# One-core convolution block on Trainium2: band normalisation, apply rounds, x1 statistics and convolution units in another order

## What was changed

On VectorE, the second half of the band is left to ScalarE in every step that has a new image; the order of the two halves of the halo copies follows. `finish(0)` moves ahead of the last four logit chunks. On TensorE one unit more stands ahead of the maximum, the sum over the maximum stands ahead of the second group of transposes, the last apply round is issued before the weight correlation, and the units behind it are dealt out anew. The statistics of x1 are made in one go, ahead of the kernel's norm and arithmetic, and their variance is spread one unit before the step ends. ScalarE takes the last x1 round before it squares the kernel. The filler matmuls of the first steps have other operands and other numbers.

```diff
--- before.py
+++ after.py
@@ -378,7 +378,7 @@
             def step(t, slot, conv=True, kern=True, first=True, ahead=True):
                 k, c = t - 1, t - 2
                 if kern:
-                    halos(k, 1 - slot, (1, 0) if conv else (0, 1))
+                    halos(k, 1 - slot, (0, 1) if first else (1, 0))
                 if conv:
                     store(c, 0)
                 if kern:
@@ -574,35 +574,35 @@
                 def idle(n):
 
                     if not conv and first:
-                        keep_warm(n)
+                        for _ in range(n):
+                            nc.tensor.matmul(conv_ps[:, 0, :], ident, const_sb[:, 0:BANK], start=True, stop=True)
 
                 if first:
                     make_logits(t, slot, 0, used=kern)
                 fill(3)
-                idle(1)
+                idle(2)
                 if first:
                     make_logits(t, slot, 1, used=kern)
-                fill(3)
-                idle(3)
+                fill(4)
+                idle(4)
                 if first:
 
                     pe.wait_ge(max_own, per(t, 1, 1))
                     nc.tensor.transpose(ps_maxT, mx2[:], ident).then_inc(max_turned, 1)
                     turn_logits(t, 0)
-                    turn_logits(t, 1)
-                fill(1)
-                if first:
                     pe.wait_ge(max_across, per(t, 1, 1))
                     nc.tensor.matmul(ps_max, const("ones", 1), gmx[:], start=True, stop=True
                                      ).then_inc(max_spread, 1)
-                fill(3)
+                    turn_logits(t, 1)
+                fill(2)
                 idle(2)
                 if first:
                     turn_logits(t, 2)
                 fill(1)
                 if first:
                     turn_logits(t, 3)
-                fill(1)
+                fill(2 if first else 5)
+                idle(1)
 
                 def make_qk():
                     if first:
@@ -657,29 +659,34 @@
                 next(applied, None)
                 next(applied, None)
                 if kern:
+                    idle(3)
                     pe.wait_ge(k_shifted, per(k, 128, 128))
                     correlate()
                 next(applied, None)
                 if kern:
                     correlate_last()
-                fill(1)
-                if kern:
+                next(applied, None)
+                if not first:
+                    fill(1)
+                if kern:
+                    idle(1)
                     correlate_weight(k)
-                next(applied, None)
-                fill(1)
-                if kern:
+                    fill(1)
                     kernel_norms(k)
-                fill(2)
-                if kern:
+                    fill(2)
+                    idle(2)
                     place_kernel(k)
-                fill(1)
+                if not kern:
+                    idle(2)
                 if first:
                     if kern:
                         pe.wait_ge(knrm_max, per(k, 1, 1))
                     column_mean(own[1][:, 0:1], ps_mean, y_own, t, y_mean)
+                fill(3)
+                idle(1)
+                if first:
+                    column_mean(spread[1][:], ps_var, y_spread, t, y_var)
                 fill(CHUNKS * K)
-                if first:
-                    column_mean(spread[1][:], ps_var, y_spread, t, y_var)
 
             run_steps(setup, step)
 
@@ -829,12 +836,11 @@
                 take_logits(1)
                 take_logits(2)
                 take_logits(3)
-                if kern:
+                if kern and not first:
                     normalise_band(k, 1 - slot)
-                for n in range(4, CHUNKS - 1):
+                finish(0)
+                for n in range(4, CHUNKS):
                     take_logits(n)
-                finish(0)
-                take_logits(CHUNKS - 1)
                 if first:
                     dve.wait_ge(logit_out, per(t, CHUNKS, CHUNKS))
                     V.tensor_reduce(mx2[:], mx[:], AX.X, ALU.max).then_inc(max_own, 1)
@@ -894,24 +900,26 @@
                                     ).then_inc(qk_scaled, 1)
                 if ahead:
                     x_stats_norm(1 - slot, range(3, XPIECES))
-                x1_stats_bn(range(0, 4))
-                finish(5)
-                if kern:
-                    kernel_norm(k)
-                x1_stats_bn(range(4, 6))
-                if kern:
-                    make_kernel(k)
-                finish(6)
-                if kern:
-                    spread_kernel(k, 1 - slot)
+                x1_stats_bn(range(0, 6))
                 if first:
 
                     y_link(x1_stats_bn(range(6, CHUNKS)))
                     own_stats(1, y_link, y_own)
+                if not first:
+                    finish(5)
+                if kern:
+                    kernel_norm(k)
+                    make_kernel(k)
+                if first:
+                    finish(5)
+                if kern:
+                    spread_kernel(k, 1 - slot)
+                if first:
                     mean_offset(1, t, y_link, y_mean, mean[1], y_spread)
+                finish(6)
+                if first:
+                    variance(1, t, y_var, y_vareps)
                 finish(7)
-                if first:
-                    variance(1, t, y_var, y_vareps)
 
             run_steps(setup, step)
 
@@ -924,12 +932,14 @@
                 act.wait_ge(setup_zero, SETUP_ZEROS)
                 A.activation(warm[:], half_power[:], ACT.Exp)
 
-            def normalise_band(b, slot):
+            def normalise_band(b, slot, halves):
 
                 act.wait_ge(x1_out, per(b, CHUNKS, CHUNKS))
                 act.wait_ge(y_neg, per(b, 1, 1))
-                A.activation(band[slot][0][0:64, :, 1:1 + W], x1[b % 3][0:64], ACT.Identity,
-                             bias=neg_mr[0:64], scale=rstd[1][0:64]).then_inc(band_own[0], 1)
+                for h in halves:
+                    own_rows = slice(64 * h, 64 * h + 64)
+                    A.activation(band[slot][h][own_rows, :, 1:1 + W], x1[b % 3][own_rows], ACT.Identity,
+                                 bias=neg_mr[own_rows], scale=rstd[1][own_rows]).then_inc(band_own[h], 1)
 
             def square_kernel(b):
                 act.wait_ge(ak_done, per(b, 1, 1))
@@ -983,7 +993,7 @@
             def step(t, slot, conv=True, kern=True, first=True, ahead=True):
                 k, c = t - 1, t - 2
                 if kern:
-                    normalise_band(k, 1 - slot)
+                    normalise_band(k, 1 - slot, (0, 1) if first else (0,))
                 if first:
 
                     act.wait_ge(max_ready, per(t, 1, 1))
@@ -1022,9 +1032,9 @@
                     A.activation(corr_sb[:], ps_corr, ACT.Copy, scale=qk_scale[:]).then_inc(corr_out, 1)
                     A.activation(corr_last_sb[:], ps_corr_last, ACT.Copy, scale=qk_scale[:]
                                  ).then_inc(corr_out, 1)
+                take_x1(3)
+                if kern:
                     square_kernel(k)
-                take_x1(3)
-                if kern:
                     spread_kernel(k, 1 - slot)
 
             run_steps(setup, step)
```

More of the change, by code:

```diff
@@ L679, in step @@
                     column_mean(own[1][:, 0:1], ps_mean, y_own, t, y_mean)
-                fill(CHUNKS * K)
+                fill(3)
+                idle(1)
                 if first:
                     column_mean(spread[1][:], ps_var, y_spread, t, y_var)
+                fill(CHUNKS * K)
             run_steps(setup, step)
@@ L896, in step @@
                     x_stats_norm(1 - slot, range(3, XPIECES))
-                x1_stats_bn(range(0, 4))
-                finish(5)
+                x1_stats_bn(range(0, 6))
+                if first:
+                    y_link(x1_stats_bn(range(6, CHUNKS)))
+                    own_stats(1, y_link, y_own)
+                if not first:
+                    finish(5)
                 if kern:
                     kernel_norm(k)
-                x1_stats_bn(range(4, 6))
-                if kern:
                     make_kernel(k)
-                finish(6)
+                if first:
+                    finish(5)
                 if kern:
@@ L907, in step @@
                 if first:
-                    y_link(x1_stats_bn(range(6, CHUNKS)))
-                    own_stats(1, y_link, y_own)
                     mean_offset(1, t, y_link, y_mean, mean[1], y_spread)
-                finish(7)
+                finish(6)
                 if first:
                     variance(1, t, y_var, y_vareps)
+                finish(7)
             run_steps(setup, step)
@@ L1024, in step @@
                                  ).then_inc(corr_out, 1)
-                    square_kernel(k)
                 take_x1(3)
                 if kern:
+                    square_kernel(k)
                     spread_kernel(k, 1 - slot)
```

## The program it belongs to

```
def att(x, w_phi, w_theta, w_g, w_mask):          # ic = 16, n = h*w/2
    phi1 = softmax(conv1x1(x, w_phi).reshape(b, -1)).reshape(b, c, n)
    g1   = softmax(conv1x1(x, w_g).reshape(b, -1)).reshape(b, c, n)
    theta = conv1x1(x, w_theta).reshape(b, c, n)
    y = (g1 @ phi1.T) @ theta
    return conv1x1(y.reshape(b, ic, h, w), w_mask)

def corr(x, w_qk, weight, temperature):
    q, k = split(conv(x, w_qk, stride 3))         # each divided by its L2 norm
    attn[i, j] = <q shifted by (i, j), k>         # 5 x 5 shifts, per channel pair
    ak = conv(attn, weight, 3 x 3); ak = ak / max(norm(ak), EPS)
    kern = weight + ak * temperature              # a 3 x 3 kernel per image
    return relu(conv(x, kern, padding 1))

x = x + att(gn(x), ...)                           # this sum is x1 below
x = x + corr(gn(x), ...)                          # gn: each channel by its mean and variance
```

## Baseline

| what | value |
|---|---|
| median of 3 runs | 566.79 us (563.89 to 566.89) |
| the profiled execution, its own time | 568.04 us |
| its span in the profile | 565.6 us |
| TensorE (PE) busy | 491.7 us, 87% of the span |
| VectorE (DVE) busy | 262.8 us, 46% |
| ScalarE (ACT) busy | 172.8 us, 31% |
| GpSimd (POOL) busy | 25.1 us, 4% |
| mean granted TensorE clock | 0.933 |
| chain that ended last | TensorE 64%, VectorE 21%, ScalarE 4%, DMA queue issue 4% |

### One profiled run, no edit

One profiled execution on the slowest core, in us unless ns is written; L12 is line 12 of the kernel. 1 busy time (PEld: TensorE's weight loads), 2 busy tenths in 40 slices (PEclk: granted clock), 3 DMA queues, 4 the chain that ended last, 5 costly groups with the idle time before them and its releaser, 6 DMA issues.

```text
span 565.6 us, 8288 instructions
## 1 busy us (share of the span) xinstructions
PE 491.7 (87%) x3364; PEld 230.6 (41%) x3364; DVE 262.8 (46%) x681; ACT 172.8 (31%) x394; POOL 25.1 (4%) x37
## 2 busy tenths in 40 slices
PE   6986887599988999889988999889988999868996
PEld 2351545234633455234632455233542455212631
DVE  6667714563647424653646515464646113610131
ACT  1044532243432334133432333143432333303000
POOL 1000001000100001000100001000100000000000
PEclk9997998699998999789998899799998899989899
DMA  9606701761357512971356602972313603282334
GB/s 246 137 0 146 153 18 49 150 147 40 103 116 167 128 48 61 220 149 38 103 107 155 150 24 80 195 157 58 105 37 75 150 21 89 70 187 59 81 75 111
DMA packets 52724, 59.48 MB, mean 105 GB/s; under 512 B 5888, under 2 KB 43216, under 8 KB 51664
## 3 DMA queue, kind: packets, MB, share of 16 engines
q1 hardware_dynamic: 52688, 58.97, 45.2%
HBM read 17.98 MB, written 16.78 MB: 61 GB/s over the span
## 4 chain that ended last, share of the span: by engine, by line
PE 64%; DVE 21%; ACT 4%; SPq 4%; issue 4%; DMA 2%; POOL 0%; POOLq 0%; DVEq 0%
PE conv_ps L415 20%; PE wide L493 11%; DVE raw L814 6%; PE wide L482 6%; PE mats L513 5%; PE mats L529 5%; DVE bn L821 4%; PE wide L546 4%; ACT raw L996 4%; PE wide L467 3%; DVE band L728 3%; SPq L362 3%; PE conv_ps L430 2%; PE cols L425 2%; PE wide L503 2%
## 5 line engine op out<-in xcount | busy, mean ns | idle before, releaser
L415 PE MATMUL conv_ps<-band,conv_w 128*64 128x512 f32 x768 | 196.9, 637 | 0.0
L706 DVE SCALAR_TENSOR_TENSOR x<-conv_ps,x 128x512 f32<-128x512 f32 x64 | 43.9, 686 | 100.2 <-PE conv_ps L415 100.0
L415 PEld LDWEIGHTS conv_ps<-band,conv_w 128*64 128x64 f32 x768 | 49.3, 141 | 86.9 <-issue 85.0
L996 ACT ACTIVATE raw<-wide,neg_max 128x512 f32<-128x512 f32 x64 | 43.1, 685 | 99.5 <-DVE neg_max L847 80.3
L493 PE MATMUL wide<-band,weight_sb 128*64 128x462 f32 (+1 forms) x192 | 59.5, 776 | 8.5 <-DMA band<-band 5.3
L1013 ACT ACTIVATE x<-wide,mean_x 128x512 f32<-128x512 f32 x64 | 39.6, 685 | 63.9 <-PE wide L546 63.9
L931 ACT ACTIVATE band<-x,neg_mr,rstd 64x4096 f32<-64x4096 f32 x8 | 30.5, 3808 | 66.0 <-DVE neg_mr L827 66.0
L814 DVE TENSOR_SCALAR_CACHE_REDUCE raw<-wide 128x512 f32<-128x512 f32 x64 | 41.3, 686 | 12.7 <-PE wide L467 12.5
L513 PE MATMUL mats<-kT,qT 128*128 128x160 f32 x224 | 35.9, 322 | 6.6 <-DMA kT<-kT_ends 6.6
L821 DVE BATCH_NORM_STATS2 bn<-x 128x6 f32<-128x512 f32 x64 | 40.0, 680 | 1.5 <-ACT x L1013 1.3
L733 DVE BATCH_NORM_STATS2 bn<-xin 128x6 f32<-128x512 f32 x64 | 38.9, 679 | 2.5 <-DMA xin<-x 2.5
(11 more groups left out here) (93 smaller groups left out, 361.0 us busy)
## 6 DMA issues: line engine op xcount, KB each, us to landing
out<-x SPq DMA_DIRECT2D x128, 128.0 KB, 2.4
band<-band SPq DMA_DIRECT2D x32, 503.8 KB, 6.2
xin<-x SPq DMA_DIRECT2D x28, 512.0 KB, 8.5
kT<-kT SPq DMA_DIRECT2D x16, 196.0 KB
kT<-kT_ends SPq DMA_DIRECT2D x16, 196.0 KB
xin<-x SPq DMA_DIRECT2D x8, 192.0 KB, 4.2
weight_sb<-weights SPq DMA_DIRECT2D x1, 816.5 KB, 7.2
xin<-x SPq DMA_DIRECT2D x4, 128.0 KB, 5.4
```

Source lines behind the costliest of these rows:

```text
L415: mm = nc.tensor.matmul(conv_ps[64 * h:64 * h + 64, c % CONV_BANKS, :], conv_w[slot][:, h, kw, :], band[slot][h][:, PPC * c:PPC * (c + 1), ...
L706: V.scalar_tensor_tensor(y, conv_ps[:, c % CONV_BANKS, :].rearrange("p (g w) -> p g w", w=W), 0.0, y, ALU.max, ALU.add).then_inc(y_out, 1)
L996: A.activation(logits[:, r, i, :, IC * h:IC * (h + 1)], turned_in[:, i], ACT.Exp, bias=neg_max[:, i:i + 1], accum_out=part[:, i, n:n + 1]) ...
```

## Forecast, written ahead of the run

Full steps were taken as bound by TensorE, busy 59.34 of 64.60 us. Removed waits and low clock less new waits gave 5.4 us a step, 32 us over six: 566.8 - 32 = 535 us, range 522 to 554 us.

## Timing with the edit

Run time went down by 8.5%.

The changed kernel takes 518.27 us (median of 4 runs, 516.63 to 518.96) against 566.73 us for the kernel before (median of 4, 563.89 to 566.89). The ratio is 0.915, 95% interval 0.9119 to 0.9181: 48.5 us less.

The account below looks back on a forecast made before the run.

Parts of the forecast that it names:

- Two waits on VectorE, both removed, 4.2 us a step: Full steps: TensorE's idle 2.07 us before the maximum and 2.13 us before the x1 statistics both go.
- Low clock worth 3.5 us a step: Full steps: matmuls slowed by low clock lose 1.7 us behind the second wait, estimated as much behind the first.
- A new wait on the kernel, 1 us: Full steps, statistics moved before the kernel's arithmetic: TensorE newly waits on the kernel, giving 1 us back.
- A new wait for the copies of the band, 1.3 us: Before the strided convolution: later band copies land about 321 us, wanted near 319.5; 1 to 1.5 us charged.
- 5.4 us a step, 32 us in six: Sum over the six full steps: 2.07 + 2.13 + 3.5 - 1 - 1.3 = 5.4 us each.
- The second step gains 1 us, the first loses 1: Opening steps: the second, without convolution, gains about 1 us; the first may lose 1 us by longer fillers.
- The last two steps keep their order: Last two steps: their order stays as before, with no gain or loss counted.
- VectorE's 2.42 us for the band held up the maximum: Before the logits' maximum: VectorE's band half delays it 2.42 us; moving it off should remove all 2.07 us idle.
- The way to slower, late copies and a low clock in the strided convolution: Strided convolution, 7.33 us: band copies 3 us late, TensorE waits, clock drops, 572 us; chance of slower 0.04.

## Review

### Why the time fell more than predicted

The kernel runs ten steps, six of them full ones with a new image and a convolution. The main cause: in each full step TensorE stood idle twice for VectorE, ahead of the maximum of the logits (2.07 us in five of the steps, 0.91 us in the first of them) and 2.13 us ahead of the statistics of x1, and behind most of these waits its granted clock fell to the lower level of 1.2 GHz for part of the work. The change removes both waits. The step t = 4, of 64.52 us, became one of 55.46 us: 4.2 us less idle time (5.26 to 1.07 us) and 4.9 us less busy time for the same work (59.26 to 54.39 us, clock 0.92 to 1.00). That idle time caused the low clock is shown by a run of the old kernel in which both waits were filled with unused matmuls: VectorE's results came as late for TensorE as ever, and four of its steps still fell from 63.6 to 64.65 us to 60.08 us, at clock 1.00. DMA traffic is ruled out, since the DMA share in the same stretches stayed at 1.12 and 1.07 there.

The Trainium skill, in "TensorE: Matmul & The Clock Gate", section "Why this matters for your kernels", advises against idle gaps between bursts of matmuls above a certain length, or the clock falls to its lower level. The traces agree with the direction. They differ in the length: waits of 2.07 and 2.13 us, which are shorter than the gaps that the section warns of, were enough here, though not in every step, and for this kernel the measurement decides.

The step that failed: of the gain of a full step the forecast gave back 2.3 us for two new waits of TensorE, 1 us on the kernel and 1.3 us for the copies of the band. In their place the trace shows 0.3 us more on the kernel and nothing more in front of the convolution that reads the band. That is 2 us a step, 12 us in six steps, of the 14.5 us that these steps gained beyond the forecast. Smaller terms were mis-sized too. Point by point:

- *Two waits on VectorE, both removed, 4.2 us a step.* Right. Neither is left in any full step.
- *Low clock worth 3.5 us a step.* About right on the average, in part by luck. TensorE's busy time fell by 4.0, 4.5, 4.9, 5.0, 3.0 and 2.1 us in the six full steps, 3.9 us in the mean. The split was wrong: I gave each wait 1.7 us of its own. Behind the second wait of the step t = 5 the clock is low (0.51) from 360.50 to 367.50 us, on into the next step, which costs about twice that; behind the first wait it stayed full in two of the six steps; and the first full step had about 2.6 us of its 4.0 from waits of the step before. With the second wait removed alone, the first stood open at 2.07 us, in most steps with clock 1.00 behind it, and such a step fell from 64.6 to 57.9 us.
- *A new wait on the kernel, 1 us.* Wrong, the first failed term. Before, TensorE already waited 0.53 us there, and it now waits 0.83 us: 0.3 us more.
- *A new wait for the copies of the band, 1.3 us.* Wrong, the second. TensorE waited 0.2 to 0.3 us for them in three of the full steps and 0.84 us in two; in the sixth it waited 0.95 us at this place, by the profile for ScalarE. The mean is 0.56 us, and before it already stood 0.53 us there, for ScalarE's exponentials. I let the landing of 6.1 us begin after all three copies were issued, at about 321 us, that is 20 us into the step. In the trace of the changed kernel the last landing is counted from 231.13 us, while its issue still runs, and ends 5.88 us later, 17.95 us into the step. ScalarE also began 0.8 us earlier (2.14 instead of 2.96 us after the first logits), as the variance is now ready sooner. The chain of waits has it (start, length, what):

```profile
228.86 1.59 SPq L340
...
231.13 5.88 DMA band<-band
237.14 7.32 PE wide L493 x24
```

- *5.4 us a step, 32 us in six.* It was 7.8 us a step, 46.5 us in six. Without the 2.3 us charged for new waits, the sum is 7.7 us.
- *The second step gains 1 us, the first loses 1.* Undersized. The second gained 4.8 us and the first part lost 2.7 us. In the second step, which has no convolution to fill with, TensorE waited 2.40 us for the kernel and then 3.14 us for the statistics, and the low clock (0.88) came on top; the forecast had no term for these waits. With the second half of the change alone (the new order of apply round and x1 statistics) it fell from 58.4 to 53.99 us, with the first half alone (band and maximum) to 57.5 us.
- *The last two steps keep their order.* Wrong, worth 1.0 us. In the ninth step three more units of the convolution now stand ahead of the strided convolution, and its wait for the band's copies fell from 5.33 to 2.72 us.
- *VectorE's 2.42 us for the band held up the maximum.* Half right. With the band put back on VectorE the changed kernel took 520.0 us instead of 518.3, and its step 56.19 us instead of 55.46; TensorE waited 1.09 us for the maximum. The unit of 1 us in front of the maximum covers half of the wait by itself.
- *The way to slower, late copies and a low clock in the strided convolution.* It did not happen: that convolution took 7.32 us, as before.

The two halves of the change, each alone on the old kernel, gave 19.1 and 30.4 us, and together with the old fillers 45.0 us, on one chip. The second half is the larger since it takes the wait on the statistics and, in most steps, all the low clock. New fillers in the first steps added nothing that is clear of the noise (518.34 us without them, 518.27 us with them).

What stays open: which of two equal waits is followed by the low clock. With the second wait filled and the first left open, four of five waits of 2.07 us were followed by it and one was not: that step took 60.08 us, and another, alike up to there, had 0.61 and took 61.76 us. I found no row of the traces that tells them apart. Why one open wait was followed by low clock in four steps of five here, but in one of five where the second half of the change stood in the fillers' place, is open too.

### What to carry to other kernels

Where a busy TensorE stands idle for about 2 us once or twice in a loop step, look at the granted clock and at the same instruction in both places: here each microsecond of wait cost about one more in slow matmuls (3.8 us less idle time and 3.9 us less busy time a full step), and taking out one of two waits removed more than its own length. Put independent units ahead of the wait first (with one unit there, moving 2.42 us of VectorE's work away as well gave only another 0.7 us a step), and make the results that TensorE waits for ahead of those that it doesn't. Charge a new wait only after placing its last releaser on the time axis of the new order, with queue and landing overlapped and with the waits that are already there.

### What the runs showed of the hardware

- A wait of 2.1 us can be enough for TensorE's clock to fall to the lower level behind it: in the six full steps of the old kernel nine of eleven waits of 2.07 or 2.13 us were followed by low clock. Unused matmuls in its place prevent it: eight convolution records took 3.68 us behind the wait and 1.94 us behind the same stretch filled. In the filled steps these fillers cost nothing, 60.08 us with both waits filled and the same 60.08 us in the one step where the first was open and the clock stayed full.
- Two waits in a step cost more here than the two apart: from t = 3 to t = 6 TensorE was busy 57.4 to 59.4 us with both, 55.6 to 57.1 us with only the wait on the statistics (the first half of the change alone), 54.5 to 56.1 us with only the one on the maximum (the second half alone), 54.4 us with neither. This is one profiled execution each, and not shown to hold in general: with the second wait filled by unused matmuls, the first alone was followed by low clock in three of these four steps.
- Matmuls kept their full rate at a DMA share of 1.12 (239 GB/s).
